# Five moves in the order of a pipelined attention

### What is the reference?

```python
q = rope(h @ w_q) * scale;  kv = rope(h @ w_kv)
lkv = _ln(concat(prev_window(kv), kv), g_local, b_local)
pkv = softmax(gkv_seg @ w_proj, axis=-2)          # within a segment of 16
gkv = _ln(sum(gkv_seg * pkv), g_global, b_global)
sim = concat([mask(q @ gkv.T), mask(q @ lkv.T)])
out = softmax(sim) @ concat([gkv, lkv]) @ w_out + b_out
x = x + ga * out
h = _layernorm(x) * (1 + cb) + sb
topk_vals, topk_idx = top_k(h @ router_w, 2)      # lists of tokens for 4 experts
```

### What does the change do?

- Pair 2: the content `pos` moves from A0 to A1 (ahead of `pkT`). TensorE makes it after the output projection instead of before the query projection. VectorE takes key variance and segment weights first, in that order, and list positions after them.
- Pair 4: VectorE does `pooled_norm` (which drains `G` from A0, where the key projections follow) ahead of `layernorm1`.
- The reciprocals of pairs 5, 6 and 7 are taken later in their own pair (behind the key cosine, or the key rotation), no longer at the start of the next pair. Pairs 0 to 4 keep theirs.
- Pair 7: ScalarE copies keys 2 and 3 out ahead of the pair's exponentials.

```diff
--- before.py
+++ after.py
@@ -304,8 +304,8 @@
         r_step = sem("r_step"); ln2_rstd = sem("ln2_rstd"); n2_done = sem("n2_done"); h2_done = sem("h2_done")
         t_step = sem("t_step"); t_exp = sem("t_exp"); slot_out = sem("slot_out"); kv_rstd = sem("kv_rstd"); g_rstd = sem("g_rstd")
         scat = (sem("scat0"), sem("scat1")); count_mm = sem("count_mm"); count_out = sem("count_out")
-        bank0 = Bank(sem("a0_full"), sem("a0_drained"), "lgT:E pos:M out:L h2T:L G:E kv00:N kv10:N kT1:E kT3:E")
-        bank1 = Bank(sem("a1_full"), sem("a1_drained"), "pkT:E hT:N kv01:N router:L kv11:N gkT:E kT0:E kT2:E")
+        bank0 = Bank(sem("a0_full"), sem("a0_drained"), "lgT:E out:L h2T:L G:E kv00:N kv10:N kT1:E kT3:E")
+        bank1 = Bank(sem("a1_full"), sem("a1_drained"), "pos:M pkT:E hT:N kv01:N router:L kv11:N gkT:E kT0:E kT2:E")
         where = {}
         for b, t in ((bank0, A0), (bank1, A1)):
             for name, _ in b.order:
@@ -569,8 +569,6 @@
                     last = heads if hp > 0 else late
                     if heads:
                         scores(n, slot, bp, hp)
-                    if slot > 1 and hp == 2:
-                        pos_mm(slot, slot - 2)
                     if late and hp == 4:
                         h2T_mm(slot, slot - 1)
                     if norm and hp == 4:
@@ -586,6 +584,8 @@
                         q_proj(n + 1, slot + 1, np_, 0)
                     if late and hp == 2:
                         out_mm(slot, slot - 1)
+                    if slot > 1 and hp == 2:
+                        pos_mm(slot, slot - 2)
                     if early and hp == 4:
                         G_mm(slot, slot + 1)
                     if late and hp == 5:
@@ -691,13 +691,13 @@
                             act.wait_ge(t_step, bank1_router_read)
                         act.activation(h2T[:], A0[:, 0:NT], ACT.Identity, bias=modT[:, MSB, bass.ds(l, 1)],
                                        scale=modT[:, MCB, bass.ds(l, 1)]).then_inc(bank0.drained, 1)
+                    if early and hp == 7:
+                        for c in (2, 3):
+                            keys_out(c)
                     if heads:
                         if n >= 2:
                             act.wait_ge(pT_mm, n - 1)
                         exponentials(n, hp)
-                    if early and hp == 7:
-                        for c in (2, 3):
-                            keys_out(c)
                     if (late if hp < 2 else heads):
                         m = n - 2
                         act.wait_ge(o_mm, m + 1)
@@ -991,11 +991,11 @@
 
             def list_places(slot, b):
                 T = T_STEPS * b
-                bank0.wait_full(dve, "pos", slot)
+                bank1.wait_full(dve, "pos", slot)
                 dve.scalar_tensor_tensor(out=pos[:], in0=cst("iota")[:, None, 0:E0].broadcast_to([P, TILES, E0]),
-                                         scalar=float(TOK), in1=A0[:, 0:TILES * E0].rearrange("p (t e) -> p t e", t=TILES),
-                                         op0=ALU.mult, op1=ALU.add).then_inc(bank0.drained, 1)
-                bank0.wait_emptied(dve, "pos", slot)
+                                         scalar=float(TOK), in1=A1[:, 0:TILES * E0].rearrange("p (t e) -> p t e", t=TILES),
+                                         op0=ALU.mult, op1=ALU.add).then_inc(bank1.drained, 1)
+                bank1.wait_emptied(dve, "pos", slot)
                 for k in range(2):
                     i = dve.tensor_tensor(hp_[:, k], hot[:, k], pos[:], ALU.mult)
                 i.then_inc(t_step, 1)
@@ -1020,13 +1020,15 @@
                 b, l, r = slot + 1, slot - 1, slot + 2
                 for hp in range(HP):
                     n = slot * HP + hp
-                    last = heads if hp > 0 else late
-                    m, pb = n - 1, (hp - 1) % 2
-                    if last:
+
+                    def reciprocals(m):
                         dve.wait_ge(s_exp, 4 * (m + 1))
                         if m >= 2:
                             dve.wait_ge(p_norm, m - 1)
-                        dve.reciprocal(rZ[:, pb], Z[:, pb]).then_inc(z_recip, 1)
+                        dve.reciprocal(rZ[:, m % 2], Z[:, m % 2]).then_inc(z_recip, 1)
+
+                    if heads and 1 <= hp <= 5:
+                        reciprocals(n - 1)
                     if heads:
                         dve.wait_ge(s_mm, n + 1)
                         for t in (1, 0):
@@ -1045,11 +1047,11 @@
                         segment_softmax(slot, b)
                     if slot > 1 and hp == 1:
                         choose(slot - 2)
+                    if early and hp == 2:
+                        kv_variance(b)
+                        segment_weights(b)
                     if slot > 1 and hp == 2:
                         list_places(slot, slot - 2)
-                    if early and hp == 2:
-                        segment_weights(b)
-                        kv_variance(b)
                     if late and hp == 2:
                         if known_zero(l):
                             for k in range(2):
@@ -1068,10 +1070,10 @@
                         dve.tensor_tensor(wkvl[:], wkv, wkvh[:].bitcast(F32), ALU.subtract).then_inc(w_low, 1)
                     if norm and hp == 4:
                         input_low(slot, r)
+                    if early and hp == 4:
+                        pooled_norm(slot, b)
                     if slot < NB - 3 and hp == 4:
                         layernorm1(r + 1)
-                    if early and hp == 4:
-                        pooled_norm(slot, b)
                     if slot == -1 and hp == 5:
                         dve.wait_ge(w_high, 2)
                         dve.tensor_tensor(wql[:], wq, wqh[:].bitcast(F32), ALU.subtract).then_inc(w_low, 1)
@@ -1079,15 +1081,23 @@
                         pooled_variance(b)
                     if norm and hp == 5:
                         kv_cosine(slot, r, 0)
+                    if heads and hp == 5:
+                        reciprocals(n)
                     if late and hp == 5:
                         router_rows(slot, l)
                     if early and hp == 6:
                         pooled_keys(slot, b, np_)
                     if norm and hp == 6:
                         kv_rotate(r, 0)
+                    if heads and hp == 6:
+                        reciprocals(n)
+                    if norm and hp == 6:
                         kv_cosine(slot, r, 1)
                     if norm and hp == 7:
                         kv_rotate(r, 1)
+                    if heads and hp == 7:
+                        reciprocals(n)
+                    if norm and hp == 7:
                         kv_center(r, 0)
 
             def rotate_queries(n, buf):
```

### What does the profiler show before the change?

The page is one execution under the profiler, slowest core; times in us unless marked ns, Lnnn a source line. Parts: engine busy times, 40 slices in busy tenths (PEclk is TensorE's granted clock), DMA queues, the critical chain, the costliest instruction groups (busy, mean ns, idle before and its releaser), DMA issues. The chain is left out here.

```text
span 1514.4 us, 29868 instructions
## 1 busy us (share of the span) xinstructions
PE 1191.7 (79%) x9426; PEld 942.0 (62%) x9426; DVE 932.6 (62%) x2134; ACT 826.6 (55%) x2183; POOL 742.1 (49%) x750
## 2 busy tenths in 40 slices
PE   3278898888889983898899899899947977888445
PEld 1155666666666762898899789789814544454235
DVE  5787686877877533745744754754434677785533
ACT  1256776767787762666666666666612433342101
POOL 2647548575595213565566556556652333111223
PEclk7588999989999995999999999999966999996558
DMA  6500000000000004202003000000062554321144
GB/s 184 167 3 3 1 3 3 8 10 1 10 3 8 10 8 171 87 24 111 12 11 121 11 11 10 8 12 10 7 183 71 91 108 83 60 39 20 23 140 132
DMA packets 153550, 74.98 MB, mean 50 GB/s; under 512 B 99992, under 2 KB 144408, under 8 KB 153304
## 3 DMA queue, kind: packets, MB, share of 16 engines
q1 hardware_dynamic: 145464, 64.84, 16.7%
q0 software_dynamic: 3072, 6.31, 1.3%
q10 hardware_dynamic: 4896, 2.36, 0.5%
HBM read 53.20 MB, written 19.76 MB: 48 GB/s over the span
## 5 line engine op out<-in xcount | busy, mean ns | idle before, releaser
L1504 POOL TENSOR_TENSOR hl<-hid,hh 128x256 fp32r<-128x256 f32 x396 | 293.8, 744 | 219.1 <-ACT hh L1481 215.8
L1547 DVE SCALAR_TENSOR_TENSOR hid<-GU,gub,sg 128x256 f32<-128x256 f32 x396 | 190.4, 481 | 194.7 <-ACT sg L1475 117.1
L1375 PE MATMUL GU<-xh,wh 128*128 128x256 f32 x792 | 233.5, 295 | 39.6 <-DVE wl L1523 30.5
L1475 ACT ACTIVATE sg<-GU,gub 128x256 f32<-128x256 f32 x396 | 187.8, 474 | 123.8 <-PE GU L1377 122.5
L1376 PE MATMUL GU<-xl,wh 128*128 128x256 f32 x792 | 225.8, 285 | 0.0
L1377 PE MATMUL GU<-xh,wl 128*128 128x256 f32 x792 | 225.5, 285 | 0.0
L1375 PEld LDWEIGHTS GU<-xh,wh 128*128 128x128 f32 x792 | 152.3, 192 | 49.2 <-issue 27.6
L1481 ACT CAST hh<-hid 128x256 fp32r<-128x256 f32 x396 | 158.1, 399 | 25.8 <-DVE hid L1547 25.3
L1376 PEld LDWEIGHTS GU<-xl,wh 128*128 128x128 f32 x792 | 152.7, 193 | 0.0
L1377 PEld LDWEIGHTS GU<-xh,wl 128*128 128x128 f32 x792 | 152.5, 193 | 0.0
L1033 DVE TENSOR_REDUCE negmax<-S 128x2 f32<-128x544 f32 (+1 forms) x128 | 69.1, 581 | 90.6 <-PE S L495 90.6
(11 more groups left out here) (327 smaller groups left out, 2965.0 us busy)
## 6 DMA issues: line engine op xcount, KB each, us to landing
raw<-in_expert_w SPq DMA_DIRECT2D x4, 2688.0 KB, 12.0
late<-in_w SPq DMA_DIRECT2D x20, 256.0 KB, 5.8
raw<-in_expert_w SPq DMA_DIRECT2D x4, 1152.0 KB, 6.2
list<-zero SPq DMA_DIRECT2D x4, 1024.0 KB, 8.9
modb<-mod_d SPq DMA_DIRECT2D x8, 384.0 KB, 4.2
early<-rel_d SPq DMA_DIRECT2D x1, 3072.0 KB, 13.3
qkv_d<-qkv SPq DMA_DIRECT2D x48, 64.0 KB
early<-in_w SPq DMA_DIRECT2D x12, 256.0 KB, 4.3
```

The costliest lines, as they stand in the source:

```text
L1375: pe.matmul(out, lhs[0], rhs[0], start=start, stop=False, skip_group_check=True)
L1475: act.activation(sg[:, c % BUFS], GU[c % BUFS][:, 0:TT], ACT.Silu, bias=gub[:, GATE, e * CH0 + c:e * CH0 + c + 1]).then_inc(silu, 1)
L1504: pool.tensor_tensor(hl[:, b], hid[:, b], hh[:, b].bitcast(F32), ALU.subtract).then_inc(hid_lo, 1)
L1547: dve.scalar_tensor_tensor(out=hid[:, c % BUFS], in0=GU[c % BUFS][:, TT:2 * TT], scalar=gub[:, UP, e * CH0 + c:e * CH0 + c + 1], in1=sg[:, ...
```

### How fast was the old version?

| what | us |
|---|---|
| median of 3 runs (lowest to highest) | 1512.04 (1510.55 to 1512.47) |
| the profiled execution's own time | 1516.29 |
| its span | 1514.4 |
| whole span, busy: PE, DVE, ACT, POOL | 1191.7, 932.6, 826.6, 742.1 |
| 206 to 268 us (62 us, about one slot), busy: PE, DVE, ACT, POOL | 53.72, 48.40, 45.45, 38.39 |
| mean granted TensorE clock, 206 to 268 us | 0.92 |
| 85 to 560 us: ACT prob L648 waited for DVE rZ L1029 | 24.0 (15 times) |
| 85 to 560 us: PE A L398 waited for DVE gc L904 | 10.7 (5 times) |
| 85 to 560 us: PE S L490 waited for ACT kT L661 | 10.5 (6 times) |
| 85 to 560 us: PE A L536 waited for DVE pos L995 | 8.4 (6 times) |

### What was expected?

No engine is full; the bound changes from pair to pair. Terms of 2.7, 0.5 and 0.3 us sum to 3.5 us in six middle passes, 21 us, cut to 17 for VectorE's chain: 1495 us, 8 in 10 between 1485 and 1506.

### Did it help?

About level: a run takes 0.49% less time than it did.

The changed kernel took 1502.3 us (median of 20 runs, 1494.11 to 1513.32) against 1509.97 us before (20 runs, 1502.77 to 1516.21): a ratio of 0.9951, 95% interval 0.9927 to 0.9975. That is some 7 us faster, where 17 were forecast. The profiled execution took 1503.68 us, with a span of 1501.8 us. Each profile shows one execution, and the profiled one of the kernel before took 1516.29 us, more than any of its 20 runs.

The account below looks back on a forecast made before the run.

Parts of the forecast that it names:

- First step: Pair 4 to 5: pooled norm before statistics starts key projections about 2.2 us sooner, clock falls less; 2.7 us a pass.
- Second step: Pair 2: the other bank removes the output projection's 1.41 us wait, but VectorE's residual chain remains; 0.5 us counted.
- Third step: Pairs 6, 7, 0: earlier reciprocals and keys free ScalarE and TensorE, but VectorE has gapless work; 0.3 us counted.
- The named way to slower: Reciprocals in their own pair make VectorE wait for exponentials, 1.5 us in three pairs of six passes; 1522 us, slower 0.03.

### Why was the prediction wrong?

The forecast was 1495 us with a range of 1485 to 1506. The time of 1502.3 us lies in that range, and the direction was right, but the measured gain is about 7 us and 17 were forecast. (A slot is one batch's pass, about 60 us long, and its heads are taken in eight pairs, 0 to 7; the time of a pair is that from its row maximum on VectorE to the next.) The main cause of the shortfall is a stretch at TensorE's half clock. Before, it lay in pair 0, where VectorE had other work for all but 1.36 us (in slot 2). The change lengthened it and moved it to the end of pair 0 and to pair 1, where VectorE and ScalarE wait for the scores. In the profiles, one execution each, pair 1 took 12.4 us more over the slots and pair 0 1.7 us more. With the idle time in front of it filled by matmuls that nobody reads, and nothing else changed, the kernel took 1482.53 us, 0.9838 of the time before (interval 0.98 to 0.9875); pair 1 gave back 13.7 us and pair 0 9.5 us.

- First step: swapping pooled norm and statistics takes the 2.45 us gap in front of the key projections away, and half of the clock's loss there, 2.7 us a slot. Right in mechanism, and close in size: in slot 2 the projections started with no idle time and took 0.40 us each, not 0.63. Pair 4 shrank by 16.6 us in all and pair 5 grew by 2.0, together 14.6 us, or 2.4 us in each of six slots. By itself, though, this move timed at 0.9977 (0.9943 to 1.0012); in its profile a part of the gain went back to a slow output projection in pair 2 (5.40 us, not 3.81) and to a slow pair 1 in one slot (7.76 us, not 5.24).
- Second step: the other bank removes the 1.41 us wait of the output projection, but only 0.5 us a slot counts. Right, a little small: pair 2 shrank by 4.8 us and pair 3 grew by 1.5 us, together 3.3 us over six slots. This part was not run by itself.
- Third step: in pairs 6, 7 and 0 VectorE has work without a gap, so earlier reciprocals and keys are worth only 0.3 us a slot. This step failed. VectorE's pace did hold in pairs 6 and 7 (7.52 and 7.14 us before, 7.48 and 7.17 after in slot 2). In pair 0 it had a gap already before the change: the next maximum waited 1.36 us for scores, of which 0.8 us were the low clock's (0.56 us with the clock up). And freeing TensorE was taken to cost nothing. In slot 2 it now did pair 0 in one go at the full clock, then stood idle 3.72 us until VectorE had the logits, the clock fell to 0.50, and pair 0 took 7.53 us instead of 6.94, pair 1 7.30 instead of 4.78. The term put at 0.3 us gained a slot was a loss: with both moves undone pairs 0 and 1 together took 21.2 us less over the slots. I counted what the low clock would give back in pair 4 and not where else it could fall.
- With both end moves undone the kernel took 1486.9 us (0.9842 of before, 0.9796 to 0.9887); with the reciprocals' move alone undone 0.985 (0.9787 to 0.9914), with the keys' move alone undone 0.985 (0.9801 to 0.9899). The keys' move alone, made on the kernel before, gave 1.0017 (0.998 to 1.0053). With the keys' move alone undone pair 1 was still slow in two slots (7.70 and 7.66 us), with the reciprocals' move undone in none. So the full loss came from the two together, beside the other parts; the two alone were not put on the kernel before. Without them the first two steps held: the 64 pairs took 435.47 us against 459.98 before, 24.5 us less, of which 5.7 us lie in pair 0, where the low stretch was mostly gone too.
- The named way to slower, VectorE waiting for the exponentials of its own pair, did not come about: in slots 0 to 5 every reciprocal that was moved started with no idle time in front of it.

The first row maximum also came 3.1 us sooner (86.26 us, 89.41 before), which the forecast had left out. It came at 89.32 us with the pooled norm's move alone and at 88.97 us with the keys' move alone, but at 86.25 to 86.34 us in every variant that kept the moves in pair 2. Of these it is probably key variance ahead of segment weights, as it acts before the first pair; that move was not run by itself.

The Trainium skill, "TensorE: Matmul & The Clock Gate", section "HAM oscillation — how this bites in real kernels", describes a kernel whose bursts of matmuls are parted by waits for DMA: the clock falls in each wait, and each next burst starts slow. By that rule pair 1 pays in every slot in which one long wait precedes it. The trace agrees where the wait was 3.70 to 3.72 us: in all of slots 2 to 6 of the changed kernel pair 1 took 7.30 to 7.70 us, and with the wait filled 4.78 to 5.10 us. In slot 0, behind 5.60 us, the ten score matmuls took 1.94 us, but pair 1 took 4.54 us, as before the change. With the keys' move undone the wait was 2.57 to 2.61 us, and pair 1 paid in two of slots 2 to 6.

### What carries over to other kernels?

When a change lets TensorE finish early in front of a wait that stays, look at where the idle time collects and at what runs right behind it: 3.72 us in one piece cost pair 1 2.5 us a slot. The same amount in three pieces was safer, not safe: it cost pair 1 nothing with both end moves undone, and 2.5 us in one slot with the pooled norm's move alone. Filling the wait kept pair 1 fast in every slot. A low clock costs little in a stretch where the other engines have work (0.8 us in pair 0 before the change); before reordering, mark each low stretch of the trace as on or off the path, and ask where it goes. Test the parts of a change in combination: here two harmless-looking moves (the late reciprocals and the keys first) gave away two thirds of what the rest gained (ratio 0.9951 with them, 0.9842 without), and putting back either one restored nearly all of it (0.985 both times).

### What did the runs show of the hardware?

Matmuls that nobody reads made a kernel faster: 98 of them, 14 in each of seven slots, in a wait of TensorE, took the ratio to the kernel before from 0.9951 to 0.9838. In slot 2 they ran for 3.51 us and left 0.44 us of idle time in front of the logits.

Idle time alone did not decide whether the clock fell. With the keys' move undone, TensorE waited 2.57 us in slot 2 and then ran the ten score matmuls in 1.94 us, and waited 2.60 us in slot 3 and ran them in 1.07 us. Before the change a wait of 1.76 us ahead of pair 0 was followed by 0.64 and 0.51 granted in the next 8 us, and with both end moves undone the same wait of 1.76 us at the same place was followed by 1.00. In slots 1 and 4 of that same run the wait of 1.76 us was followed by score matmuls of 1.94 and 1.93 us. The 3.7 us waits of the changed kernel in slots 2 to 6 were all followed by a slow pair 1.

The Trainium skill, "TensorE: Matmul & The Clock Gate", section "What's actually happening", says that the monitor behind the clock runs free of the kernel, so the point of change varies with where the work lands. The two nearly equal waits with unlike outcomes fit that; no run here varied the phase by itself, so it stays open whether that is their reason.
